# Local attention with probabilities times rows of x first, division on GpSimd, and another cycle order

## The edit

The product order becomes (attn @ x) @ (Wv Wo). The v projection is gone. Once a layer `fold` makes a 128x128 matrix Wv Wo per head on TensorE (wvo). The blocks that DMA lays out for the windows are now rows of x (xb, four slots, read from rows) in place of v. PX0 and PX1 multiply x rows by the transposed probabilities, giving 128 columns of x per head already transposed, ScalarE copies them to SBUF (pxT), and O0 and O1 multiply by wvo, sixteen products of 128 columns into one accumulation. TZ0, TZ1 and WO are gone, and so are their copies. The sums now come from a reduction on VectorE over the probabilities (DN), and GpSimd multiplies the probabilities by their reciprocals (NP) ahead of T0 and T1. The order lists and the sharing of banks are new, and a layer is 36 cycles.

```diff
-FIRST_CYCLE, LAST_CYCLE = -1, ALL_TILES + 1
+FIRST_CYCLE, LAST_CYCLE = -2, ALL_TILES + 1
 LOOP_FROM, LOOP_TO = 2, 30
 
 
-TENSOR_ORDER = [("TZ1", -2), ("X", 1), ("S", -1), ("TZ0", -2), ("Q0", 1), ("V0", 0), ("K0", 1), ("V1", 0), ("WO", -2),
-                ("T1", -1), ("T0", -1), ("K1", 1), ("TQ1", 0), ("TK1", 0), ("PV1", -1), ("Q1", 1), ("TK0", 0), ("TQ0", 0),
-                ("PV0", -1)]
-
-SCALAR_ORDER = [("TZ1", -2), ("X", 1), ("TZ0", -2), ("Q0", 1), ("RN", 0), ("V0", 0), ("E", -1), ("K0", 1), ("V1", 0),
-                ("T1", -1), ("T0", -1), ("TQ1", 0), ("K1", 1), ("TK1", 0), ("Q1", 1), ("TK0", 0), ("TQ0", 0)]
-
-VECTOR_ORDER = [("PV0", -2), ("ROT2", 0), ("S", -1), ("ROT0", 1), ("ROT1", 1), ("WO", -2), ("SUM1", 1), ("SUM0", 1),
-                ("PV1", -1), ("ROT3", 1), ("SUM3", 1), ("SUM2", 1)]
-
-POOL_ORDER = [("ROT2", 0), ("RN", 0), ("U1", 0), ("U0", 0), ("ROT1", 1), ("ROT0", 1), ("KP", 1), ("ROT3", 1), ("CL", 1)]
-
+TENSOR_ORDER = [("X", 2), ("O0", -2), ("TK0", 0), ("TQ0", 0), ("O1", -2), ("TK1", 0), ("T0", -1), ("K0", 2), ("T1", -1),
+                ("TQ1", 0), ("Q0", 2), ("PX1", -1), ("S", 0), ("PX0", -1), ("Q1", 2), ("K1", 2)]
+
+SCALAR_ORDER = [("TQ0", -1), ("TK1", -1), ("T0", -2), ("K0", 1), ("T1", -2), ("TQ1", -1), ("Q0", 1), ("RN", 0), ("PX1", -2),
+                ("PX0", -2), ("Q1", 1), ("E", -1), ("X", 2), ("K1", 1), ("TK0", 0)]
+
+VECTOR_ORDER = [("S", -1), ("ROT2", 1), ("DN", -1), ("ROT3", 1), ("SUM3", 1), ("O1", -2), ("SUM2", 1), ("ROT1", 2),
+                ("ROT0", 2), ("SUM0", 2), ("SUM1", 2)]
+
+POOL_ORDER = [("ROT0", 2), ("ROT1", 2), ("U1", 1), ("NP", 0), ("ROT2", 2), ("ROT3", 2), ("CL", 2), ("KP", 2), ("RN", 2),
+              ("U0", 2)]
+
+FOLDS = (-2, -2)
+SLOTS = 4
 CHUNKS = ("Q0", "K0", "Q1", "K1")
-BANK_OF = {"V0": 0, "TQ0": 0, "T1": 0, "TK1": 0, "X": 0,
-           "T0": 1, "Q0": 1, "TK0": 1, "TZ1": 1,
-           "Q1": 2, "TQ1": 2, "K0": 2,
-           "V1": 3, "TZ0": 3, "K1": 3,
-           "PV0": 4, "PV1": 4, "WO": 4}
+BANK_OF = {"T1": 0, "O0": 0,
+           "TQ0": 1, "Q1": 1, "K0": 1,
+           "X": 2, "TK0": 2, "Q0": 2, "T0": 2,
+           "TK1": 3, "K1": 3, "TQ1": 3,
+           "PX0": 4, "PX1": 4}
...
+        wqk = m.sb("lo_wqk", [P, 2 * INNER])
+        wvT = m.sb("lo_wvT", [P, PAIRS, P])
+        wo = m.sb("lo_wo", [P, PAIRS, P])
+        wvo = m.sb("lo_wvo", [P, 2, 2, QUAD, P])
...
+        xb = [m.sb(f"lo_xb{s}", [P, BLOCKS, P]) for s in range(SLOTS)]
...
+        weights = m.sb("lo_weights", [P, PAIRS, 2, 2 * WINDOW])
+        pxT = m.sb("lo_pxT", [P, 2, 2, QUAD, P])
...
+        zs = ps[:, Z_BANK:Z_BANK + 2, :].rearrange("p h (j q) -> p h j q", q=P)
...
+                def load_blocks(l, tile):
 
                     n = l * ALL_TILES + tile
-                    sp.wait_ge(val_done[0], n + 1)
-                    sp.wait_ge(val_done[1], n + 1)
-                    sp.wait_ge(zn_done[0], n + 1)
-                    sp.wait_ge(zn_done[1], n + 1)
+                    k = n % SLOTS
+                    sp.wait_ge(rows_loaded[k], 16 * ROW_DMAS * (n // SLOTS + 1))
+                    if n >= SLOTS:
+                        for piece in ("PX0", "PX1"):
+                            sp.wait_ge(filled[4], uses_before((n - SLOTS) // ALL_TILES, piece, (n - SLOTS) % ALL_TILES) + 1)
                     for h in range(2):
                         o = LOC_HD * h
-                        sp.dma_start(vb[par][o:o + WINDOW, 0], val[1 - par][P - WINDOW:P, h]).then_inc(vb_loaded[par], 16)
-                        sp.dma_start(vb[par][o + WINDOW:o + 2 * WINDOW, 0], val[par][0:WINDOW, h]).then_inc(vb_loaded[par], 16)
+                        sp.dma_start(xb[k][o:o + WINDOW, 0], rows[(k - 1) % SLOTS][P - WINDOW:P, :]).then_inc(xb_loaded[k], 16)
+                        sp.dma_start(xb[k][o + WINDOW:o + 2 * WINDOW, 0], rows[k][0:WINDOW, :]).then_inc(xb_loaded[k], 16)
                         for b in range(1, BLOCKS):
-                            sp.dma_start(vb[par][o:o + 2 * WINDOW, b], val[par][WINDOW * (b - 1):WINDOW * (b + 1), h]).then_inc(vb_loaded[par], 16)
+                            sp.dma_start(xb[k][o:o + 2 * WINDOW, b], rows[k][WINDOW * (b - 1):WINDOW * (b + 1), :]).then_inc(xb_loaded[k], 16)
...
+                        load_blocks(l, tile)
                         if tile + 2 < ALL_TILES:
-                            load_rows(l, tile + 2, tile % 2)
-                        if tile == ALL_TILES - 4:
+                            load_rows(l, tile + 2)
...
+                    elif piece == "NP":
+                        pool.wait_ge(rden_done, n + 1)
+                        for g in range(2):
+                            pool.wait_ge(probT_done[g], n + 1)
+                        pool.tensor_tensor(weights[:].rearrange("p j h k -> p (j h) k"), prob[:].rearrange("p j h k -> p (j h) k"),
+                                          rden[:].rearrange("p (h x) -> p h x", x=1).broadcast_to([P, 2 * PAIRS, 2 * WINDOW]),
+                                          ALU.mult).then_inc(weights_done, 1)
...
-                        pe.wait_ge(exp_done, n + 2)
+                        pe.wait_ge(weights_done, n + 1)
                         for j in range(QUAD):
-                            last = pe.transpose(bank_of(piece)[:, j * P:(j + 1) * P], prob[:, QUAD * g + j].rearrange("p h k -> p (h k)"), keep.ident[:])
-                    elif piece in ("PV0", "PV1"):
+                            last = pe.transpose(bank_of(piece)[:, j * P:(j + 1) * P], weights[:, QUAD * g + j].rearrange("p h k -> p (h k)"), keep.ident[:])
+                    elif piece in ("PX0", "PX1"):
                         pe.wait_ge(probT_done[g], n + 2)
-                        if piece == "PV1":
-                            pe.wait_ge(vb_loaded[par], 16 * VB_DMAS * (n >> 1) + 16 * VB_DMAS)
-                        pe.nop(nofuse=True)
-                        for j in range(QUAD):
-                            for b in range(BLOCKS):
-                                w = slice(WINDOW * b, WINDOW * (b + 1))
-                                for h in range(2):
-                                    o = slice(LOC_HD * h, LOC_HD * (h + 1))
-                                    last = pe.matmul(zs[w, h, j], probT[o, QUAD * g + j, w], vb[par][o, b, QUAD * g + j],
-                                                     start=(j == 0), stop=True, skip_group_check=True)
-                    elif piece in ("TZ0", "TZ1"):
-                        pe.wait_ge(zn_done[g], n + 3)
-                        for j in range(QUAD):
-                            last = pe.transpose(bank_of(piece)[:, j * P:(j + 1) * P], zn[:, QUAD * g + j].rearrange("p h d -> p (h d)"), keep.ident[:])
-                    elif piece == "WO":
-                        for k in range(2):
-                            pe.wait_ge(znT_done[k], n + 2)
-                        for c in range(PAIRS):
-                            last = pe.matmul(ps[:, Z_BANK, 0:P], znT[:, c, :], wo[:, c * P:(c + 1) * P], start=(c == 0), stop=(c == PAIRS - 1))
+                        pe.wait_ge(xb_loaded[n % SLOTS], 16 * XB_DMAS * (n // SLOTS + 1))
+                        if tile == 0:
+                            pe.wait_ge(wvo_done, 2 * l + 2)
+                        for b in range(BLOCKS):
+                            w = slice(WINDOW * b, WINDOW * (b + 1))
+                            for h in range(2):
+                                o = slice(LOC_HD * h, LOC_HD * (h + 1))
+                                last = pe.matmul(zs[:, h, :, w], xb[n % SLOTS][o, b, :], probT[o, QUAD * g:QUAD * (g + 1), w], start=True, stop=True)
+                    elif piece in ("O0", "O1"):
+                        pe.wait_ge(pxT_done[g], n + 1)
+                        if tile == 0:
+                            pe.wait_ge(wvo_done, 2 * l + 2)
+                        for h in range(2):
+                            for j in range(QUAD):
+                                k = 2 * QUAD * g + QUAD * h + j
+                                last = pe.matmul(bank_of("O0")[:, 0:P], pxT[:, g, h, j, :], wvo[:, g, h, j, :], start=(k == 0), stop=(k == 4 * QUAD - 1))
+                        signal = filled[BANK_OF["O0"]] if g else first_half
                     last.then_inc(signal, 1)
+
+                def fold(l, g):
+                    pe.wait_ge(wv_loaded, 16 * WV_DMAS * (l + 1))
+                    if g:
+                        pe.wait_ge(wvo_done, 2 * l + 1)
+                    for j in range(QUAD):
+                        for h in range(2):
+                            o = slice(LOC_HD * h, LOC_HD * (h + 1))
+                            last = pe.matmul(zs[:, h, j], wvT[o, QUAD * g + j, :], wo[o, QUAD * g + j, :], start=True, stop=True)
+                    last.then_inc(folded, 1)
...
-                    elif piece in ("PV0", "PV1"):
-                        dve.wait_ge(filled[4], uses_before(l, piece, tile) + 1)
```

(118 more changed lines are left out.)

41 lines of the change are left out of this document (18 added, 23 removed).

## The program it belongs to

```python
DIM, DEPTH, HEADS, DIM_HEAD, WINDOW = 128, 6, 16, 64, 32
INNER = HEADS * DIM_HEAD                      # 1024

def attn_layer(x, Wqkv, qs, ksc, Wo):         # x is shift_tokens(x)
    q, k, v = split_heads(x @ Wqkv)           # 16 heads of 64
    q = rotary(l2norm(q) * qs)                # rotary with a scale, k with its inverse
    k = rotary(l2norm(k) * ksc)
    sim = q @ k2.T * 8.0                      # windows of 32 queries, 64 keys: own window and the one before
    attn = softmax(where(mask, -max, sim))
    out = attn @ v2                           # 64 keys x 64 columns per window and head
    return merge_heads(out) @ Wo              # 1024 -> 128

for i in range(DEPTH):
    x = attn_layer(shift_tokens(x), Wqkv[i], q_scale[i], k_scale[i], Wo[i]) + x
    x = ffn_layer(shift_tokens(x), ln_g[i], ln_b[i], W1[i], b1[i], W2[i], b2[i]) + x
```

## Baseline

| | |
|---|---|
| time, median of 3 runs | 5799.75 us (5787.38 to 5801.31) |
| the profiled execution | 5803.98 us |
| its span | 5802.2 us |
| PE busy over the span | 5312.0 us (92%) |
| DVE / ACT / POOL busy over the span | 71% / 56% / 43% |
| mean granted TensorE clock | 0.979 |

### One profiled run, no edit

One profiled execution on the slowest core, in us unless ns is written; L12 is line 12 of the kernel. 1 busy time (PEld: TensorE's weight loads), 2 busy tenths in 40 slices (PEclk: granted clock), 3 DMA queues, 4 the chain that ended last, 5 costly groups with the idle time before them and its releaser, 6 DMA issues. The chain is left out here.

```text
span 5802.2 us, 206831 instructions
## 1 busy us (share of the span) xinstructions
PE 5312.0 (92%) x84096; PEld 3446.5 (59%) x84096; DVE 4113.6 (71%) x7828; ACT 3272.0 (56%) x5900; POOL 2471.1 (43%) x3169
## 2 busy tenths in 40 slices
PE   3999999994999997998999989998999899989998
PEld 2777777772222224666566656665666566656665
DVE  4555555555888885777677767775877577757775
ACT  2555555552888884555465545553665365636653
POOL 2000000005111115665566646664666466646663
PEclk9999999996999999999999999999999999999999
DMA  1000000000000003333232323332333233323332
GB/s 32 2 2 2 2 2 2 2 2 3 1 1 1 1 1 92 75 77 79 54 79 74 76 60 76 74 75 60 78 73 76 63 74 74 81 58 76 78 75 65
DMA packets 266242, 272.31 MB, mean 47 GB/s; under 512 B 147934, under 2 KB 163164, under 8 KB 264284
## 3 DMA queue, kind: packets, MB, share of 16 engines
q1 hardware_dynamic: 265308, 259.14, 17.8%
HBM read 25.12 MB, written 4.19 MB: 5 GB/s over the span
## 5 line engine op out<-in xcount | busy, mean ns | idle before, releaser
L1450 POOL TENSOR_TENSOR lo_rot<-lo_by_cos,lo_by_sin 128x512 f32<-128x512 f32 x768 | 968.5, 1272 | 475.0 <-DVE lo_by_sin L1669 447.1
L1537 PE MATMUL lo_ps<-lo_wqkv,lo_xT 128*128 128x512 f32 x2304 | 1132.3, 614 | 31.2 <-DVEq L1671 14.2
L1476 POOL TENSOR_TENSOR lo_unit<-lo_rot,lo_rnorm 128x1024 f32<-128x1024 f32 x384 | 722.8, 1903 | 15.4 <-POOL lo_rnorm L1467 0.7
L1060 DVE TENSOR_REDUCE fa_row_max<-fa_ps 128x1 f32<-128x512 f32 x1024 | 648.5, 684 | 105.1 <-PE fa_ps L989 96.4
L1667 DVE TENSOR_TENSOR lo_by_cos<-lo_ps,lo_tables 128x512 f32<-128x512 f32 x768 | 529.3, 689 | 259.1 <-ACT lo_square L1777 155.8
L1537 PEld LDWEIGHTS lo_ps<-lo_wqkv,lo_xT 128*128 128x128 f32 x2304 | 399.7, 194 | 361.9 <-issue 301.3
L1777 ACT ACTIVATE lo_square<-lo_ps 128x512 f32<-128x512 f32 x768 | 455.5, 593 | 238.8 <-PE lo_ps L1537 178.4
L1094 ACT ACTIVATE fa_prob<-fa_ps 128x1024 f32<-128x1024 f32 x512 | 509.1, 1024 | 118.7 <-PE fa_ps L999 74.9
L1812 ACT COPY lo_znT<-lo_ps 128x512 f32<-128x512 f32 x384 | 224.8, 585 | 622.4 <-PE lo_ps L1582 621.8
L1676 DVE TENSOR_REDUCE lo_sumsq<-lo_square 128x8 f32<-128x512 f32 x768 | 491.3, 681 | 85.1 <-DVE lo_by_sin L1669 44.7
L1542 PEld LDWEIGHTS lo_ps<-ident,lo_unit 128*128 128x128 f32 x3072 | 358.0, 141 | 203.0 <-issue 177.9
(11 more groups left out here) (174 smaller groups left out, 9752.0 us busy)
## 6 DMA issues: line engine op xcount, KB each, us to landing
lo_vb<-lo_val SPq DMA_DIRECT2D x1152, 130.0 KB
lo_vb<-lo_val SPq DMA_DIRECT2D x768, 65.0 KB
lo_wqkv<-in_Wqkv SPq DMA_DIRECT2D x6, 1536.0 KB, 7.2
lo_rows<-y_in SPq DMA_DIRECT2D x192, 32.0 KB
ff_xs<-y_mid SPq DMA_DIRECT2D x48, 128.0 KB
lo_rows<-y_in SPq DMA_DIRECT2D x192, 28.0 KB
ff_xs<-y_mid SPq DMA_DIRECT2D x48, 112.0 KB
lo_wo<-in_Wo SPq DMA_DIRECT2D x6, 512.0 KB, 8.4
```

Source lines behind the costliest of these rows:

```text
L1060: dve.tensor_reduce(row_max[:, s, t, k, half:half + 1], shared(piece), AX.X, ALU.max).then_inc(reduced, 1)
L1450: pool.tensor_tensor(rot[:, c].rearrange("p h d -> p (h d)"), by_cos[:, c % 2], by_sin[:, c % 2], ALU.add).then_inc(rot_done[c], 1)
L1476: pool.tensor_tensor(unit[:, a:b].rearrange("p c h d -> p (c h) d"), rot[:, a:b].rearrange("p c h d -> p (c h) d"), rnorm[:, a:b].rearrang ...
L1537: last = pe.matmul(bank_of(piece), xT[par][:], wqkv[:, col:col + 512], start=True, stop=True)
```

## On the chip

The edit saved 0.98% of the run time.

The changed kernel took 5739.45 us (median of 4 runs, 5732.61 to 5745.03), beside 5797.68 us for the kernel before on the same chip: ratio 0.9902, 95% interval 0.9884 to 0.9919. That is 58 us, 1.0% less. On another chip the two took 5733.3 and 5771.04 us, ratio 0.9934 (0.9915 to 0.9953). The changed kernel moved by 6 us between the chips and the kernel before by 27 us, so the gain is 38 to 58 us.

What follows compares the result with a forecast made beforehand. TensorE, busy 95.32 of 100 us, was taken to set the pace of 192 local tiles at 15.80 us; 145 us saved less 20 us given back left about 5675 us, range 5585 to 5790 with 8 chances in 10.

Steps and rivals of the forecast that it cites:

- the term for what is given back: Per layer: the fold, a 36th cycle and a longer last tile cost 2 to 5 us, 20 us in all.
- What the steady state gives: TensorE per tile in the local layers: net 0.6 to 0.9 us less, 0.75 times 192 tiles = 145 us.
- what is removed: TensorE per tile: v products 1.80, PV0 and PV1 two times 0.94, TZ0 and TZ1 about 1.1, WO 1.95; about 6.7 us.
- What is added: TensorE per tile: O0 and O1 3.90 us, twice the passes of WO, and PX 1.95 to 2.2 us.
- what I added for weight loads: PX on TensorE: 1.95 us with halves side by side, raised to 2.2 where weight loads show.
- The rival: PX halves get no overlap, PX takes 3.9 us, a tile 1.0 us more, near 5985 us; slower by over 0.3%: 0.15.
- its new product fits: GpSimd gains 1.9 us on 10.8 us a tile, between exponential and T0, T1; it still fits at 15 us a tile.

## Review

### Why the prediction was wrong

I forecast 5675 us, 5585 to 5790, from a kernel before of 5800: 125 us faster. The change brought 58 us. The main cause of what was measured: the steady part of the six layers became 153 us shorter, and the heads of the layers took 80 us of it back. The direction was right. The step that failed is the term for what is given back, "the fold, a 36th cycle and a longer last tile, 2 to 5 us a layer, 20 us in all": it measured 80 us, 13.9 us at each head between layers. (153 less 80 is the 71 us by which the spans of the two profiles differ, but for 2 us; the medians are 58 us apart.)

**What the steady state gives.** Forecast: 0.75 us a tile, 145 us. Measured: first to last tile of each layer, 153 us less in six layers; the step between tiles went from 15.67 to 14.74 us, 0.93. That the total came so near is in good part luck, since less than half of it came the way that I forecast. TensorE was busy 282.33 of 300 us in a steady stretch before, and in the changed kernel

```profile
2950.00:3250.00 300.00, 292.97 (x4576) 225.34 (x4574) 242.74 (x428) 187.26 (x325) 253.27 (x264) 1.00 0.12 25
```

(length; busy us of TensorE, weight loads, VectorE, ScalarE, GpSimd; clock, DMA share, GB/s). That is 14.75 us a tile before and 14.39 after: 0.36 us less product time, half of what I forecast. The rows that I added up for what is removed overlap at their ends: counted from each start to the next they give 6.1 us a tile and not 6.7. What is added took 5.8 us, with the products of x rows at 2.32 us in their own rows and not 1.95 to 2.2 (what I added for weight loads was an estimate that no row gave).

With the kernel before given 56 passes fewer a tile, at 0.24 us a tile more time on TensorE, this wait fell to 64.2 us and the kernel took 42 us less. So in these three kernels the wait fell with the number of tiny products (but see the halves apart in the last section), and the exchange of 128 passes of PV (2 x 0.94 us) for 32 of PX (2 x 1.16 us) paid by their number and not by their time. The page of the kernel before shows the wait, and I gave it no term.

**What the head of a layer takes back, the main cause of the miss.** From the last store of the feed-forward to the first finished tile of the next layer it was 43.5 us before and 57.4 after in the mean of five gaps, 13.9 us more. The first finished tile of the first layer came 11.6 us later, which makes 80 us. Of the 13.9:

- 3.9 us is the fold of Wv and Wo. It is only 2 x 1.16 us on TensorE, but it stands ahead of the first transpose (X) with a copy between its halves. With the fold left out of five layers the stretch up to the first row maximum fell from 32.66 to 28.80 us and the kernel took about 20 us less. This part is shown.
- 6.3 us more lie between X of the first tile and its row maximum. This part is read from the traces; no run takes it out. GpSimd now does the rotations of tile 1 between the two normalisations of tile 0 (lo_unit), where before both stood together, first before and then after:

```profile
4026.04 3.76 POOL L1476 TENSOR_TENSOR lo_unit<-lo_rot,lo_rnorm 128x1024 f32<-128x1024 f32 x2
```

```profile
3989.98 1.90 POOL L1489 TENSOR_TENSOR lo_unit<-lo_rot,lo_rnorm 128x1024 f32<-128x1024 f32 x1 [0.22 <-POOL lo_rnorm L1480]
3992.03 2.49 POOL L1463 TENSOR_TENSOR lo_rot<-lo_by_cos,lo_by_sin 128x512 f32<-128x512 f32 x2
3994.47 1.91 POOL L1489 TENSOR_TENSOR lo_unit<-lo_rot,lo_rnorm 128x1024 f32<-128x1024 f32 x1
```

  so the two take 6.40 us from start to end and not 3.76, 2.6 of the 6.3. TensorE also does projections of tile 2 ahead of the scores of tile 0. With both undone in the cycles of the fill alone the scores came no earlier and the kernel took 39 us more, since tiles 0 and 1 share buffers and banks. So the place of these pieces is not shown to be the cause, and the split of the 6.3 us stays open.
- 3.8 us more lie between the row maximum and the finished tile. The transposes of the probabilities now start 4.2 us after the exponential (lo_prob) has ended, in the mean of the five, and before it was 0.14 us. Before, then after:

```profile
4038.08 1.06 ACT L1804 ACTIVATE lo_prob<-lo_diff 128x1024 f32<-128x1024 f32 x1 [0.43 <-DVE lo_diff L1682]
4039.28 1.07 PE L1566 MATMUL lo_ps<-ident,lo_prob 128*128 128x128 f32 x8 [0.54 <-ACT lo_prob L1804]
```

```profile
4006.82 1.06 ACT L1822 ACTIVATE lo_prob<-lo_diff 128x1024 f32<-128x1024 f32 x1 [2.22 <-DVE lo_diff L1711]
4008.13 1.09 PE L1562 MATMUL lo_ps<-ident,lo_unit 128*128 128x128 f32 x8 [3.19 <-ACTq L1799]
4010.20 1.90 POOL L1496 TENSOR_TENSOR lo_weights<-lo_prob,lo_rden 128x1024 f32<-128x1024 f32 x1 [0.53 <-DVE lo_rden L1719]
4011.44 1.12 PE L1562 MATMUL lo_ps<-ident,lo_unit 128*128 128x128 f32 x4 [2.21 <-DVEq L1700]
4012.35 1.06 PE L1586 MATMUL lo_ps<-ident,lo_weights 128*128 128x128 f32 x4
```

  It looks as if GpSimd's product (lo_weights), which ends at 4012.10, held them up. It does not: with this product cut to an eighth it ended 1.5 us earlier, and the transposes (4012.35 here) came no earlier, 4.3 us after the exponential. They stand in TensorE's order behind TK1 of tile 1, which waits 2.21 us for its bank. The whole stretch was then 24.04 us, for 24.72 and 23.89 in the two profiles of the change. The granted clock of TensorE is also lower here, 0.90 and then 0.50, as the windows of the change show (columns as above):

```profile
4007.50:4010.50 3.00, 1.09 (x8) 0.86 (x8) 2.40 (x5) 2.30 (x5) 2.47 (x3) 0.90 0.25 55
4010.50:4013.50 3.00, 2.06 (x9) 2.00 (x10) 2.10 (x5) 0.64 (x2) 3.00 (x3) 0.50 0.01 1
4013.50:4016.50 3.00, 3.00 (x10) 1.86 (x10) 0.72 (x2) 1.62 (x3) 1.91 (x3) 0.50 0.01 3
```

  Two times four transposes took 1.12 and 1.06 us in the second of these windows, where four took 0.66 us at a clock of 1.00. TensorE had waited 3.19 us up to 4008.13 and 2.21 us up to 4011.44; whether that is why the clock was lower is not shown. Over the fill at this layer the mean granted clock is 0.92 before and 0.85 after. What the clock makes of the 3.8 us was not tried.

**The rival.** I gave as the strongest way to slower that the partition halves of PX do not overlap, with a time near 5985 us (1.0 us more in each of 192 tiles gives 5992, and 6012 with the 20 us given back). They overlap: 1.16 us for 16 passes, and 1.71 with the halves put one after the other, which made the kernel 171 us slower in one run. So the overlap was there, and it was worth more than the whole gain.

**GpSimd.** I said that its new product fits. It does nearly: with the product cut to an eighth the kernel took about 30 us less, 0.16 us a tile, for TensorE waits 0.2 us for it at the transposes of 161 tiles. I had put no time to it.

### What to carry to other kernels

In a software pipeline that is started anew in every layer, price the fill (from the last store of the stage ahead to the first finished tile) as carefully as the step: put every new serial piece and every further stage to it in full, times the number of layers.

### What the runs showed of the hardware that was not expected

- The same program took 5797.68 us on one chip and 5768.89 and 5771.04 us in two series elsewhere (highest and lowest of a series 14 to 28 us apart), while the changed kernel moved by 6 us. A gain of 1% should be read only from runs beside each other.
